# Folded key weights of a cross-attention formed per head on the two 64-row halves of TensorE's array

### What is the reference?

```python
q = x @ Wq.T                      # Wq: (16*64, 256)
kv = context @ Wkv.T              # context: (16, 64, 256), Wkv: (2*16*64, 256)
k, v = jnp.split(kv, 2, axis=-1)
# q, k, v -> (B, 16 heads, rows, 64)
sim = jnp.einsum('bhid,bhjd->bhij', q, k) * SCALE
attn = jax.nn.softmax(sim, axis=-1)
out = jnp.einsum('bhij,bhjd->bhid', attn, v)
```

### What was edited?

Before, a matmul of A has 128 rows: two heads' query weights stand one above the other, and the keys are laid out block-diagonally with zeros (128 columns for two heads). After, the keys are stored unpadded, 64 columns per pair of heads, head i on partitions 0 to 63 and head 8+i on 64 to 127; each matmul takes 64 rows, one head and 64 columns, the two halves of the array by turns, each into its own bank. A0 is made together with A2, and A1 together with A3. The weights are loaded in that order of heads, the clearing of the padded keys is dropped, and the order of the jobs is changed: A0, A2, SB, A1, A3, SW in place of A1, A0, A2, SB, A3, SW. SB and SW belong to the linear attention.

```diff
-    kraw = k.sb("kraw", [P, PAIRS, P])
+    kraw = k.sb("kraw", [P, PAIRS, NKV])
+    k.sb("x2T_lo_room", [P, PAIRS, NKV])
...
-        "A1": ((3, 1), (3, 0), (3, 2)), "A0": ((3, 1), (3, 1), (3, 3)),
-        "A2": ((3, 2), (3, 3), (3, 5)), "SB": ((3, 5), (3, 8), (3, 8)),
+        "A0": ((3, 2), (3, 3), (3, 5)), "A2": ((3, 2), (3, 3), (3, 5)),
+        "SB": ((3, 5), (3, 8), (3, 8)), "A1": ((3, 6), (3, 8), (3, 9)),
         "A3": ((3, 6), (3, 8), (3, 9)), "SW": ((3, 7), (3, 8), (4, 0)),
...
+    TOGETHER = {"A0": "A2", "A1": "A3"}
...
-            load_kv(sp, kraw, 0, it + 1, "k_loaded")
+            k_of = kv_scr[0, it + 1] if isinstance(it, int) else kv_scr[0, bass.ds(it + 1, 1), :, :, :].rearrange("o p r j -> (o p) r j")
+            sp.dma_start(kraw[:, :, :], k_of).then_inc(s["k_loaded"], 16)
...
+        if name in TOGETHER.values():
+            return
...
+        mates = (name, TOGETHER[name]) if name in TOGETHER else (name,)
...
-        for back, other in [before_on_bank(it, name)] + [(0, x) for x in OPERANDS.get(name, ())]:
+        for back, other in [before_on_bank(it, x) for x in mates] + [(0, x) for x in OPERANDS.get(name, ())]:
...
-            need(pe, "k_loaded", 32 * (b + 1))
-            m, hf = i % 2, i // 2
-            for r in range(PAIRS // 2):
-                pr = hf * (PAIRS // 2) + r
-                c = slice(m * P, (m + 1) * P)
-                last = pe.matmul(pw[:, r * P:(r + 1) * P], wqx[:, pr, c], kraw[:, pr, :], start=True, stop=True)
+            need(pe, "k_loaded", 16 * (b + 1))
+            c = slice(i * P, (i + 1) * P)
+            for r in range(PAIRS):
+                for g, mate in enumerate(mates):
+                    d = slice(g * NKV, (g + 1) * NKV)
+                    last = pe.matmul(pws[bank_of(mate)][:, r * NKV:(r + 1) * NKV], wqx[d, r, c], kraw[d, r, :],
+                                     start=True, stop=True)
+                    if r == PAIRS - 1 and g == 0:
+                        last.then_inc(s["prep_made"], 1)
...
+        wkv_keys = t["L0_xattn_Wkv"][0:PAIRS * P, :].rearrange("(g i d) c -> g d i c", g=2, d=NKV)
+        wq_halves = t["L0_xattn_Wq"].rearrange("(g i d) c -> g d i c", g=2, d=NKV)
...
-        pool.memset(kraw[:, :, :], 0.0)
```

### What did one profiled run look like?

The page is one execution under the profiler, slowest core; times in us unless marked ns, Lnnn a source line. Parts: engine busy times, 40 slices in busy tenths (PEclk is TensorE's granted clock), DMA queues, the critical chain, the costliest instruction groups (busy, mean ns, idle before and its releaser), DMA issues.

```text
span 1262.7 us, 22568 instructions
## 1 busy us (share of the span) xinstructions
PE 1233.2 (98%) x8080; PEld 1117.3 (88%) x8080; DVE 873.9 (69%) x1694; ACT 569.3 (45%) x1117; POOL 630.9 (50%) x986
## 2 busy tenths in 40 slices
PE   8988999999999999999999999988999999999998
PEld 7877999999999999999999999877798899899888
DVE  5557888888888888888888888888534323422435
ACT  2134555546555555465555654555423312421420
POOL 3245766756767667667676675665322112202201
PEclk9999999999999999999999999999999999999999
DMA  9921111102111111021111110230121021012001
GB/s 276 223 61 34 43 34 51 51 26 59 34 43 44 34 51 51 26 59 35 43 43 34 51 51 26 63 105 26 61 99 49 20 67 67 1 67 67 1 1 35
DMA packets 117474, 69.98 MB, mean 55 GB/s; under 512 B 74098, under 2 KB 114803, under 8 KB 117364
## 3 DMA queue, kind: packets, MB, share of 16 engines
q1 hardware_dynamic: 115332, 67.87, 18.2%
q10 hardware_dynamic: 2032, 0.66, 0.3%
HBM read 42.29 MB, written 26.22 MB: 54 GB/s over the span
## 4 chain that ended last, share of the span: by engine, by line
PE 88%; DVE 3%; issue 1%; ACT 1%; POOL 1%; POOLq 0%; DVEq 0%
PE ob L137 7%; PE ob L138 7%; PE ob L139 7%; PE sim L138 7%; PE sim L137 7%; PE sim L139 7%; PE pw L435 4%; PE pt L484 4%; PE pw L137 3%; PE pw L138 3%; PE pw L139 3%; PE pw L387 3%; PE pt L139 2%; PE pt L138 2%; PE pt L137 2%; PE pw L411 2%
## 5 line engine op out<-in xcount | busy, mean ns | idle before, releaser
L1584 POOL TENSOR_TENSOR w_lo<-w_raw,w_hi 128x2048 fp32r<-128x2048 f32 x16 | 73.8, 4612 | 222.4 <-ACT w_hi L1524 169.3
L137 PE MATMUL ob<-b_hi,pT_hi 128*128 128x256 f32 x512 | 152.5, 298 | 3.8 <-DVE pT_lo L850 3.8
L138 PE MATMUL ob<-b_lo,pT_hi 128*128 128x256 f32 x512 | 143.8, 281 | 0.0
L139 PE MATMUL ob<-b_hi,pT_lo 128*128 128x256 f32 x512 | 143.5, 280 | 0.0
L943 POOL TENSOR_TENSOR prob<-prob,rz 128x512 f32<-128x512 f32 x128 | 131.0, 1045 | 10.3 <-DVE rz L791 10.3
L706 ACT ACTIVATE prob<-prob 128x512 f32<-128x512 f32 x128 | 80.7, 631 | 110.6 <-DVE prob L843 110.0
L838 DVE TENSOR_REDUCE mx<-sim 128x8 f32<-128x512 f32 x128 | 87.8, 686 | 35.9 <-PE sim L139 34.8
L137 PEld LDWEIGHTS ob<-b_hi,pT_hi 128*128 128x128 f32 x512 | 96.8, 189 | 8.6 <-DVE pT_lo L850 7.9
L137 PE MATMUL sim<-a_hi,tT_hi 128*128 128x512 f32 x256 | 103.6, 405 | 0.0
L618 ACT ACTIVATE x<-h,nmr,rstd 128x256 f32<-128x256 f32 x128 | 76.2, 596 | 58.3 <-POOL nmr L864 53.5
L138 PE MATMUL sim<-a_lo,tT_hi 128*128 128x512 f32 x256 | 101.3, 396 | 0.0
(11 more groups left out here) (245 smaller groups left out, 3860.3 us busy)
## 6 DMA issues: line engine op xcount, KB each, us to landing
xraw<-in_x SPq DMA_DIRECT2D x16, 512.0 KB, 4.0
kv_scratch<-stage SPq DMA_DIRECT2D x32, 256.0 KB, 3.6
x_scratch<-x SPq DMA_DIRECT2D x64, 128.0 KB, 1.7
out_x<-o_sb SPq DMA_DIRECT2D x64, 128.0 KB, 1.7
w_raw<-in_L_ffn_experts_inter SPq DMA_DIRECT2D x8, 1024.0 KB, 5.0
w_raw<-in_L_ffn_experts_out SPq DMA_DIRECT2D x8, 1024.0 KB, 7.7
kraw<-kv_scratch SPq DMA_DIRECT2D x32, 128.0 KB, 3.0
vraw<-kv_scratch SPq DMA_DIRECT2D x32, 128.0 KB, 3.0
```

Source lines behind the costliest of these rows:

```text
L137: pe.matmul(out, lh, rh, start=first, stop=False)
L138: pe.matmul(out, lh, rl, start=False, stop=False)
L139: return pe.matmul(out, ll, rh, start=False, stop=last)
```

### How fast was the old version?

| what | value |
|---|---|
| time, median of 3 | 1264.33 us |
| span of the profiled execution | 1262.7 us |
| TensorE matmul busy | 1233.2 us, 98% |
| TensorE weight load busy | 1117.3 us, 88% |
| VectorE busy | 873.9 us, 69% |
| ScalarE busy | 569.3 us, 45% |
| GpSimd busy | 630.9 us, 50% |
| matmuls of A (line 435), share of the chain that ended last | 4% |

### What was expected?

The prediction took TensorE, busy 98% of the span, to bound the kernel; nothing won on the folded weights and a 2.3 us stall in some 15 batches, 35 us, gave 1298 us, with a range of 1262 to 1345 us.

### Faster or slower?

Change in run time: +5.8%.

The changed kernel takes 1337.87 us (median of 4 runs, 1335.03 to 1340.69) against 1264.41 us for the kernel before on the same chip: a ratio of 1.0578, 95% interval 1.0563 to 1.0593. The time lies inside the forecast range, but the loss is 73.5 us where about 34 were forecast.

What follows compares the result with a forecast made beforehand.

Steps and rivals of the forecast that it cites:

- Slower, because of the bank: In each batch A1/A3, right behind SB, wait for VectorE's split that frees SB's bank; chance of slower 0.79.
- the sum of 2.3 us: Stall per batch: TensorE reaches the last A at 397.5, while SB's split stays near 399.8.
- 2.3 x 15 = 35 us, so about 1298 us: Stall of 2.3 us per batch, over some 15 steady-state batches, adds 35 us to the kernel's time.
- The halves side by side, nothing won: Folded key weights: halves load side by side, two pairs in the old 0.11 us, 1.8 us for two heads' banks.
- The upper bound of 1345 us: Folded-weight loads that don't overlap would add 3.6 us of work a batch, toward 1345 us.
- Off the path: Unpadded keys, one transfer for two and the dropped clearing were said to lie off the path; no size given.

### Why was the prediction wrong?

**The main cause, shown.** The change makes the kernel 73.5 us slower chiefly because A3 takes the PSUM bank that SB has just filled: in nearly every batch TensorE stands still for about 1.5 us until VectorE has split SB (written the rest of the bank and so freed it), and behind that wait its clock mostly falls from 2.4 to 1.2 GHz for some 3 us. Of the 64 us that the loop over the batches grew, about 25 are the wait itself and 24 to 27 the low clock. With SB moved behind the two jobs, and every half-height matmul kept, the kernel takes 1297.8 in place of 1337.9 us, and in its loop neither the wait nor a low clock is left. With the old full-height matmuls in the new order it already takes 1312.2 us, so some 47 of the 73 us come with the order of the jobs.

**Slower, because of the bank: right.** The forecast was that A1 and A3, put right behind SB, would wait for SB's split. TensorE's list of waits has it with 22.7 us in 15 waits. The length forecast was 2.3 us a batch; measured were 1.5, and beside it 0.4 us ahead of the transposes of the probabilities just before, because the two banks of the first pair are now copied and split back to back and VectorE comes later to the split of the probabilities. That wait costs 6.3 us in the loop, and the two together come near the stall foreseen. That the size fits owes something to luck: the sum of 2.3 us ran only to about the start of SB's split, and with the 0.42 us of the split itself the same rows give 2.7.

**Wrong: the step "2.3 x 15 = 35 us, so about 1298 us".** The forecast took a stall of 2.3 us in each of 15 batches, added it to the time before, and so priced the stall at its length. The granted clock before was 0.998 of full speed and the prediction left it there, but behind most of these stalls the work runs at the lower clock. In the changed kernel the attention product behind the pair of jobs starts an instruction every 0.21 us instead of 0.12, and the mean clock is 0.973. Filling the wait with matmuls whose result is overwritten starts the pair no earlier, and yet the kernel falls to 1318.7 us: the lines that had run at the low clock give back 23.6 us. That is the term that was missing from the sum, and with 10.1 us in the startup and 7.0 in the folded weights themselves it makes up nearly all the rest of the loss.

**Is it the wait or the half-height work that brings the clock down?** The wait does, and half-height work can. With the old full-height matmuls in the new order the waits are the same 22.7 us, the clock falls with 9 of the 14 in the loop, and 17.1 us are lost to it there; in one batch the clock falls while TensorE still waits. In the changed kernel it falls with 13 of 14, and 27.3 us are lost. With half-height matmuls by turns and no such wait nothing is lost in the loop. With the two halves one after the other the clock falls even without a wait ahead, at 457 us for instance. So with the halves by turns it takes the wait. Whether the falls are more frequent there because of the half-height work itself, or because the loop's timing differs, was not separated. In both kernels one more fall follows a wait of 1.77 us that has nothing to do with the change; the kernel before has the same wait and no fall. Why one wait is followed by a fall and another is not stays open.

**The halves side by side, nothing won: right, but for 7 us.** The forecast took the two halves to overlap and a weight load to set the pace of each, so that two half-height instructions take the 0.11 us of one full-height one, 1.8 us for a pair of jobs. The starts of the instructions show just this: by turns two start 6 to 7 ns apart and the next two 112 ns later, and a full-height one or one on a half alone takes 111 to 112 ns too. A pair of jobs takes 1.93 us against 1.78 with the old matmuls in the new order. The difference stands at the ends: the next instruction follows the last half-height one after 203 ns, the last full-height one after 109. In a loop at full clock the folded weights take 58.0 instead of 51.0 us; about 4 of these 7 us go with the half-height form, the rest with the new order. The upper bound of 1345 us, for halves that do not overlap, was summed too low (3.6 us in 16 batches are 58 us, which makes about 1355), but they overlap.

Half-height loads last 188 ns (median) against 192 for full-height ones, and with half of the moving columns the pace stays at 112 ns. So neither the rows nor the moving columns set it; that the load of 128 columns does is the reading that fits. Cutting each matmul in two doubles the loads, and the overlap only pays that doubling back. The Trainium skill, page "TensorE: Matmul & The Clock Gate", section "LDWEIGHTS (loading the stationary operand)", says that a load's time goes by its columns and not by its rows, P / 1.2 ns; worked out from that, an estimate, it is 107 ns for 128 columns. The trace agrees on the rows, and nearly on the pace, with 111 to 112 ns from one instruction to the next at the full clock; at a granted clock of 0.50 it is 213 ns. The page "TensorEngine Tiling (Array Packing)", section "Theoretical Speedup", of the Trainium skill gives up to 2x where a dimension is 64 or less. The trace agrees, with two instructions in 112 ns by turns against one on a half alone; yet against the full-height matmuls, 1.78 us for the same products, no gain is left.

**Off the path: not quite.** Unpadded keys, one transfer for two and the dropped clearing were left out of the sum, and so was the startup. It takes 10.1 us more, of which 6.8 are clock, which is low around the first batch's half-height jobs. Another 2.1 are there already when the first product of x starts (25.5 against 23.4 us): TensorE waits 1.2 us for the load of the key weights, now split by halves, where it did not wait before. With the old matmuls and loads in the new order the startup takes 3.9 us more.

### What carries over to other kernels?

A job that takes the bank of the job just ahead of it turns that job's whole eviction into a stall; on an engine that is busy 98% of the time, look through the order of the banks before the arithmetic. Price a stall on TensorE with the clock of what comes behind it: here each microsecond waited cost about another. Splitting a matmul over the halves of the array doubles its weight loads; where the loads set the pace, as they seem to here, count them, and not the products, before expecting a gain.

### What did the runs show that was not expected?

Four matmuls a batch whose result is overwritten, put into the idle stretch of the changed kernel, made it 19 us faster, and the mean clock rose from 0.973 to 0.993. And the clock fell without any idle time ahead when the 32 instructions of a pair of jobs ran on one half after the other: it was 1.00 up to 457 us and 0.57 in the two microseconds behind, and so in 11 of the 15 batches of the loop.
